# Low parts of the V and K weights: from VectorE to GpSimd, with the weights scaled in place by ScalarE

### What is the reference?

```python
x_flat = x.reshape(b, c, n)                      # after a norm over c
qkv = jnp.einsum('dc,bcn->bdn', w_qkv, x_flat)
q, k, v = jnp.split(qkv, 3, axis=1)              # 8 heads of 64
k = jax.nn.softmax(k, axis=-1)
q = jax.nn.softmax(q, axis=-2)
qv = jnp.einsum('bhct,bhdt->bhcd', q, v)
out = jnp.einsum('bhcd,bhdn->bhcn', qv, k)
out = jnp.einsum('dc,bcn->bdn', w_proj, out.reshape(b, c, n)) + b_proj[None, :, None]
x = x + out
...
ll_up = _interp_linear_last(ll, c)               # ll: low band of the Haar transform
h = jax.nn.gelu(jnp.einsum('bfc,hc->bfh', ll_up, fc1_w) + fc1_b, approximate=False)
ll_new = jnp.einsum('bfh,oh->bfo', h, fc2_w) + fc2_b
```

### Which lines change?

For V and K, ScalarE now scales the staged weights in place and then copies the scaled weights to `wq_hi`; GpSimd subtracts the two to form `wq_lo`. ScalarE's work on V's second half is placed behind the guess of the second variance. VectorE keeps the low part of Wq alone. Before ScalarE writes the squares of the second image over the staged K weights it waits for GpSimd's two subtractions.

```diff
 (GpSimd)
+            def weight_low(part):
+                col = slice(COLUMN[part], COLUMN[part] + C)
+                for k in range(2):
+                    pool.wait_ge(w_hi_r[part], 2 * k + 2)
+                    add(wq_lo[:, rows(k), col], stage[part][:, rows(k), :], wq_hi[:, rows(k), col],
+                        ALU.subtract).then_inc(w_lo_r[part], 1)
...
             for q in range(DIRECT, FIRST):
                 first_sum(q)
+            weight_low(V_PART)
             first_low(1)
...
                 if t == 4:
                     first_low(3)
+                if t == 5:
+                    weight_low(K_PART)
             square_pair(n1, sq_c1, 0)
 (ScalarE)
-            def weight_high(part):
+            def weight_high(part, ks=(0, 1)):
                 act.wait_ge(w_scaled, 2 * part + 1)
                 col = slice(COLUMN[part], COLUMN[part] + C)
-                for k in range(2):
-                    copy(wq_hi[:, rows(k), col], stage[part][:, rows(k), :],
-                         scale=scale(part, 4)).then_inc(w_hi_r[part], 1)
+                for k in ks:
+                    source = stage[part][:, rows(k), :]
+                    if part == Q_PART:
+                        copy(wq_hi[:, rows(k), col], source, scale=scale(part, 4)).then_inc(w_hi_r[part], 1)
+                    else:
+                        copy(source, source, scale=scale(part, 4)).then_inc(w_hi_r[part], 1)
+                        act.wait_ge(w_hi_r[part], 2 * k + 1)
+                        copy(wq_hi[:, rows(k), col], source).then_inc(w_hi_r[part], 1)
...
             first_square(1)
-            weight_high(V_PART)
+            weight_high(V_PART, (0,))
             first_guess(1)
+            weight_high(V_PART, (1,))
             q_high(0, 0)
...
                 if t == 4:
                     weight_high(K_PART)
+            act.wait_ge(w_lo_r[K_PART], 2)
             square(n1, xc, sq_c1, 0)
 (VectorE)
                     dve.wait_ge(w_hi_r[part], k + 1)
-                    dve.wait_ge(w_scaled, 2 * part + 1)
+                    dve.wait_ge(w_scaled, 1)
...
             q_shift_chunk(0, 0)
-            weight_low(V_PART)
             first_scale(1)
...
-                if t == 5:
-                    weight_low(K_PART)
 (TensorE)
                 if b == 0 and j == 0:
-                    pe.wait_ge(w_hi_r[K_PART], 2)
+                    pe.wait_ge(w_hi_r[K_PART], 4)
                     pe.wait_ge(w_lo_r[K_PART], 2)
...
                 if t == 0:
-                    pe.wait_ge(w_hi_r[V_PART], 2)
+                    pe.wait_ge(w_hi_r[V_PART], 4)
                     pe.wait_ge(w_lo_r[V_PART], 2)
```

### What did one profiled run look like?

One profiled execution on the slowest core, in us unless ns is written; L12 is line 12 of the kernel. 1 busy time (PEld: TensorE's weight loads), 2 busy tenths in 40 slices (PEclk: granted clock), 3 DMA queues, 4 the chain that ended last, 5 costly groups with the idle time before them and its releaser, 6 DMA issues.

```text
span 314.1 us, 3947 instructions; the slowest of 8 cores (311.6 to 314.1 us)
## 1 busy us (share of the span) xinstructions
PE 300.0 (96%) x1484; PEld 198.3 (63%) x1484; DVE 227.4 (72%) x301; ACT 172.8 (55%) x251; POOL 157.2 (50%) x97
## 2 busy tenths in 40 slices
PE   5898999999999999999999999999899999999991
PEld 5764455555545886445544545888688878888870
DVE  0389898699489997976948567998898499622233
ACT  1288766526677620426646356662979967444430
POOL 1006749896994003375566833466254917992000
PEclk9799999999999999999999999999999999999998
DMA  5999800000021308310000000820000000033008
GB/s 136 293 330 316 264 10 3 0 2 0 2 79 55 118 17 243 105 54 2 0 2 0 0 2 1 298 104 0 0 0 0 3 0 0 2 134 135 2 0 267
DMA packets 10259, 23.41 MB, mean 75 GB/s; under 512 B 1024, under 2 KB 3200, under 8 KB 9856
## 3 DMA queue, kind: packets, MB, share of 16 engines
q1 hardware_dynamic: 10240, 23.15, 23.0%
HBM read 18.96 MB, written 4.19 MB: 74 GB/s over the span
## 4 chain that ended last, share of the span: by engine, by line
PE 85%; DVE 6%; ACT 3%; DMA 2%; issue 1%; DVEq 1%; ACTq 0%
PE ring L98 23%; PE ring L100 23%; PE ring L99 23%; PE qv_bank L100 2%; PE qv_bank L98 2%; PE qv_bank L99 2%; DMA tokens<-in_x 2%; PE ring L1438 2%; PE norm_bank L1355 2%; DVE centred L919 2%; DVE wq_lo L914 1%; PE norm_bank L98 1%; PE norm_bank L100 1%; PE norm_bank L99 1%; PE norm_bank L1242 1%
## 5 line engine op out<-in xcount | busy, mean ns | idle before, releaser
L98 PE MATMUL ring<-wq_hi,xn_hi 128*128 128x512 f16 x120 | 45.5, 380 | 0.8 <-DVE wq_lo L914 0.5
L99 PE MATMUL ring<-wq_lo,xn_hi 128*128 128x512 f16 x120 | 45.5, 379 | 0.0
L100 PE MATMUL ring<-wq_hi,xn_lo 128*128 128x512 f16 x120 | 45.5, 379 | 0.0
L1086 DVE TENSOR_TENSOR h_lo<-ring,h_hi 128x512 fp32r<-128x512 f32 x32 | 21.9, 688 | 27.9 <-PE qv_bank L100 18.3
L741 ACT ACTIVATE ring<-ring,fc1b 128x512 f32<-128x512 f32 x32 | 21.1, 660 | 30.0 <-PE ring L100 30.0
L461 POOL TENSOR_TENSOR vn_lo<-vn,vn_hi 128x512 f16<-128x512 f32 x16 | 19.4, 1214 | 25.4 <-ACT vn_hi L592 25.4
L1009 DVE SCALAR_TENSOR_TENSOR w<-fc_staged,interp_taps,w 128x512 f32<-128x512 f32 x24 | 26.8, 1115 | 0.5
L98 PE MATMUL ring<-ek_hi,mt 128*128 128x512 f32 x64 | 25.3, 395 | 0.0
L100 PE MATMUL ring<-ek_hi,mt 128*128 128x512 f32 x64 | 24.9, 389 | 0.0
L98 PE MATMUL ring<-ll_hi,w_hi 128*128 128x512 f32 x64 | 24.9, 389 | 0.0
L100 PE MATMUL ring<-ll_hi,w_lo 128*128 128x512 f32 x64 | 24.9, 389 | 0.0
(11 more groups left out here) (212 smaller groups left out, 785.7 us busy)
## 6 DMA issues: line engine op xcount, KB each, us to landing
fc_staged<-in_fc_rows SPq DMA_DIRECT2D x8, 1024.0 KB, 6.6
out_dram<-tokens SPq DMA_DIRECT2D x8, 512.0 KB, 3.2
tokens<-in_x SPq DMA_DIRECT2D x4, 512.0 KB, 12.3
tokens<-in_x SPq DMA_DIRECT2D x1, 2048.0 KB, 19.2
w<-in_fc_t SPq DMA_DIRECT2D x1, 2048.0 KB, 8.9
staged<-in_wqkv_t SPq DMA_DIRECT2D x2, 512.0 KB, 10.5
staged_v<-in_wqkv_t SPq DMA_DIRECT2D x1, 1024.0 KB, 11.4
staged<-in_wqkv_t SPq DMA_DIRECT2D x1, 1024.0 KB, 14.6
```

The costliest lines, as they stand in the source:

```text
L98: nc.tensor.matmul(out, a_hi, b_hi, start=start, stop=False, skip_group_check=skip)
L99: nc.tensor.matmul(out, a_hi, b_lo, start=False, stop=False, skip_group_check=skip)
L100: return nc.tensor.matmul(out, a_lo, b_hi, start=False, stop=stop, skip_group_check=skip)
L1086: tt(h_lo[:, i % RING, :], hbank[i % RING], h_hi[:, i % RING, :].bitcast(F32), ALU.subtract).then_inc(h_lo_r.sem, 1)
```

### How long did it take before?

| | |
|---|---|
| median of 3 runs | 315.97 us |
| the profiled execution's own time | 315.86 us |
| its span on the slowest core | 314.1 us |
| TensorE matmul (PE) busy | 300.0 us (96%) |
| VectorE (DVE) busy | 227.4 us (72%) |
| ScalarE (ACT) busy | 172.8 us (55%) |
| GpSimd (POOL) busy | 157.2 us (50%) |
| the chain that ended last | PE 85%, DVE 6%, ACT 3%, DMA 2% |

### What happened to the run time?

New time over old: 1.0284, so slower.

The changed kernel takes 324.75 us, the median of 4 runs (324.49 to 325.07), against 315.75 us for the kernel before, run beside it: 9.0 us more, a ratio of 1.0284 (95% interval 1.0265 to 1.0302). The profiled execution has a span of 323.2 us, 9.1 us over the 314.1 us of before. VectorE's busy time fell from 227.4 to 224.2 us; GpSimd's rose from 157.2 to 162.3 and ScalarE's from 172.8 to 176.3. TensorE's hardly moved (300.0 to 302.4).

What follows compares the result with a forecast made beforehand. TensorE was taken to bound the kernel from about 30 us on. The sum was 315.97 + 3.8 (V weights) + 1.5 (clock) + 2.5 (K weights) = 323.8 us, taken as 323.5, 8 times in 10 between 319.8 and 326.3.

Steps and rivals of the forecast that it cites:

- The V weights come later and TensorE waits for them: At the first value matmul: V's low weights ready near 34.0 us, values start near 34.2, 4.2 us later.
- The wait of 0.4 us behind the values goes away: At the chunk after the values, 35.57 us: its wait for VectorE vanishes, leaving +3.8 us for V.
- The clock falls in the idle stretch: At the 24 value matmuls, after nearly 5 us of idle TensorE: lower clock for part of them, +1.5 us.
- The K weights hold up chunk 5's low values: Ahead of chunk 5's vn_lo: two more GpSimd subtractions, 4.6 us, stall TensorE about 2.5 us.
- What VectorE saves isn't on the path: On VectorE: 2.95 us saved for V and about as much for K, with no gain in the time.
- The rival, that a lighter VectorE repays the delays in full: VectorE's queue, some 6 us lighter, brings later evictions and releases forward, clock kept: 316.0 us; chance within 0.2%: 0.03.
- the two delays: TensorE's later start of the values, 4.2 us (3.8 less the vanished wait), and its stall at chunk 5, 2.5 us.

Runs made afterwards that it cites:

- V's part alone: The changed kernel with K's low part back on VectorE and K's high part scaled straight from the staged weights: 319.68 to 322.25 us, ratio 1.0187.
- K's part alone: The changed kernel with V's low part back on VectorE and V's high part scaled straight from the staged weights: 318.87 us, ratio 1.0117.

### Why the prediction came out right, and which terms were off

The forecast was 323.5 us, slower, and the kernel took 324.75 us, because the values wait 3.9 us longer for V's low weights, the first of them then run at half the clock (2.5 us), and the subtraction of K's weights holds TensorE up twice later (2.0 and 1.2 us). Point by point:

- **The V weights come later and TensorE waits for them.** Right. Forecast were 4.2 us for the start of the values; the trace shows 3.9 (33.83 us against 29.95), and with V's part alone the kernel lost 5.9 us of the 9.0. This is the main cause: the first value matmuls need all of V's low weights, and these were 3.9 us later. The forecast's reason holds too. ScalarE has four passes of about 1.1 us instead of two, with the three steps of the guess between them. Its second high half was ready 3.6 us later than before (31.48 us against 27.87); from there to the first value it took 2.35 us, where it had taken 2.08. With both halves ahead of the guess the way from ScalarE's first pass to the first value, 8.03 us on the slowest core and 8.60 on the others, fell to 6.7 on all; with VectorE doing the subtraction in GpSimd's stead it fell by 0.95 us. Before the change it was 4.26 on the slowest core. So it is ScalarE's longer chain, far more than GpSimd's slower subtraction, that delays TensorE. That the forecast of this chain came so close (31.6 us for the second high half) holds for the slowest core; on the other seven ScalarE also waits 0.5 us for TensorE ahead of the guess, which the forecast didn't have.
- **The wait of 0.4 us behind the values goes away.** Right: the next chunk followed the values without a gap.
- **The clock falls in the idle stretch; 1.5 us.** The mechanism was right and the term too small. 12 of 24 value matmuls ran at 0.427 us instead of 0.216, which is 12 x 0.211 = 2.5 us. With the idle stretch filled by 21 matmuls on constants the granted clock stayed at 1.00 and the loss fell by 2.3 us, from 9.0 to 6.7.
- **The K weights hold up chunk 5's low values; 2.5 us.** Right in place and nearly in size: 2.0 us. GpSimd's two subtractions took 4.2 us (4.6 forecast) and its neighbouring work ran 1.9 us shorter, where 1.5 was forecast (an addition of a pair of rows 2.34 us instead of 3.32, a low part 1.15 instead of 2.06).
- **What VectorE saves isn't on the path.** Right for the saving: with K's part alone, where VectorE is rid of the K weights, the kernel lost 3.7 us, no less than its two waits come to (2.0 and 1.2), so no saving shows. VectorE's busy time fell by 3.2 us only, with the whole change. But the forecast counted VectorE's side as free of any cost and stopped there, and that failed. GpSimd came out of its longer list of work 3.1 us early against VectorE, which had been held up with TensorE, so that GpSimd's low parts of exp(k) fell on the last two of VectorE's three tap additions, which build the interpolated weights of the MLP. An addition lasts about as long as the GpSimd instruction beside it: 2.75 us beside a low part of exp(k), 1.4 to 1.7 beside the sums that stood there before. The three took 7.30 us instead of 4.79, and TensorE waited 1.2 us more for a k tile. With K's part alone both are there; with V's part alone the additions took 4.76 us and the wait was missing; with GpSimd's low parts held back until the additions were done they took 3.26 us, the wait was gone and the loss fell from 9.0 to 7.2 us. This term of 1.2 us was missing from the forecast.
- **The rival, that a lighter VectorE repays the delays in full (316.0 us),** would have shown as less than 2.0 us for K's part alone. That run lost 3.7 us (2.6 to 4.8 by its interval).

The sum with the measured terms: 3.9 - 0.4 + 2.5 + 2.0 + 1.2 = 9.2 us, where 9.0 was measured; the forecast's terms came to 7.8, and it took 7.5. The clock and the missing collision were short by 2.2 us together, the two delays long by 0.8. That these errors have opposite signs is luck; the delays themselves, which make up most of the loss, were forecast for the right reasons.

### What carries over to other kernels?

Before work is moved from a busy engine to an idle one, follow the result to whoever waits for it: here VectorE was 72% busy and GpSimd 50%, but TensorE waited for exactly the tensor that was moved, and the longer way through ScalarE went straight to the end. An idle stretch of the engine that bounds the kernel has a second price behind it, the slower clock of the matmuls that follow, and it can be tested in one line by filling the stretch. After a stall, look again at which engines now work side by side: those that didn't stall run ahead, and work that had stood apart can collide. What a collision costs can hang on how long the other engine's instruction is, as with the additions here.

### What did the runs show of the hardware?

- VectorE's additions with two operands in SBUF, the memory on the chip, and GpSimd's additions and subtractions hold each other up. Three additions take 2.33 us with GpSimd idle (at 102.79 us in the timeline of the kernel before), 4.79 beside GpSimd's sums of 128x512, and 7.30 with the last two beside its subtractions of 128x1024. One takes 0.75 us alone and about the time of the GpSimd instruction beside it otherwise. GpSimd's two subtractions go from 4.71 to 5.63. The Trainium skill, "SBUF — State Buffer", section "Who interferes with whom", says that a VectorE instruction with two SBUF inputs contends with a GpSimd instruction that reads SBUF. These times agree.
- After nearly the same idle stretch the clock need not fall. With both high halves ahead of the guess the granted clock was 0.50 from 30 to 36 us on core 5, after 3.1 us of waiting, and 1.00 on core 6, after 3.5 us. The first line is of core 5, the second of core 6, in the view by windows:

```profile
30.00:36.00 6.00, 5.11 (x13) 1.79 (x14) 5.90 (x10) 5.26 (x8) 3.28 (x4) 0.50 1.00 290
...
30.00:36.00 6.00, 6.00 (x30) 2.70 (x29) 5.90 (x11) 5.25 (x8) 3.84 (x4) 1.00 0.92 264
```

Two other cores of that run had waited longer, 3.7 us, and fell. What decides it on a single core stays open here; after the 4.1 us with VectorE subtracting and the 5.0 us of the change all eight cores had slow matmuls.
